# Six slots of the last layer: three for loads and three for turned cells, in place of four and two

### Which function is being tuned?

```python
def _L3_gnn_ref(x, edge_row, edge_col, edge_val, weight, bias):
    support = x @ weight
    msgs = edge_val[:, None] * support[edge_col]
    out = jax.ops.segment_sum(msgs, edge_row, num_segments=x.shape[0])
    return out + bias
...
h = jnp.maximum(_layernorm(x, axis=-1), 0.0)
x = x + _L3_gnn_ref(h, src, dst, edge_weight, L3_gnn_weight, L3_gnn_bias)
```

### What does the change do?

Slot 1 of the six moves from the row slots to the cell slots. The number of cell slots, `TURNS`, goes from 2 to 3 with it, and the length of `ROW_SLOTS` from 4 to 3; the waits in `load_to_turn`, `turn_slot` and `use_slot` are computed from these two numbers. Loads, transposes and matmuls are the same in number, size and order.

```diff
     SLOTS = 6
-    TURN_SLOTS, ROW_SLOTS = (2, 3), (4, 5, 0, 1)
+    TURN_SLOTS, ROW_SLOTS = (1, 2, 3), (4, 5, 0)
     SLOT = 8 * BANK
```

### What did one profiled run look like?

The page is one execution under the profiler, slowest core; times in us unless marked ns, Lnnn a source line. Parts: engine busy times, 40 slices in busy tenths (PEclk is TensorE's granted clock), DMA queues, the critical chain, the costliest instruction groups (busy, mean ns, idle before and its releaser), DMA issues.

```text
span 2012.5 us, 28723 instructions
## 1 busy us (share of the span) xinstructions
PE 1254.6 (62%) x7844; PEld 1023.6 (51%) x7845; DVE 985.2 (49%) x2889; ACT 199.4 (10%) x390; POOL 1264.5 (63%) x1381
## 2 busy tenths in 40 slices
PE   5465555555454546767677774999965005599678
PEld 2355455554454446767666664999921001244323
DVE  8666566566565334444444444777550000002788
ACT  3000000000000012121212120111100000001100
POOL 0677677777777777777777777777787777000000
PEclk8677677777786655555555555999877557899799
DMA  5754545556520222222223231000246006689497
GB/s 141 237 150 150 174 149 168 158 150 186 177 65 6 54 65 78 77 78 79 76 76 82 72 81 29 1 0 0 71 190 261 0 0 261 214 336 408 176 421 307
DMA packets 154645, 272.07 MB, mean 135 GB/s; under 512 B 44030, under 2 KB 100154, under 8 KB 151546
## 3 DMA queue, kind: packets, MB, share of 16 engines
q1 hardware_dynamic: 111322, 229.57, 31.7%
q0 software_dynamic: 40064, 41.32, 9.4%
q10 hardware_dynamic: 3232, 0.82, 0.2%
HBM read 215.32 MB, written 56.29 MB: 135 GB/s over the span
## 4 chain that ended last, share of the span: by engine, by line
POOL 44%; issue 23%; PE 15%; DMA 10%; DVE 4%; ACT 1%; POOLq 1%; SPq 1%; ACTq 0%; DVEq 0%
POOL rings L736 24%; POOL pairs_by_src L753 18%; PE acc L1035 7%; PE acc L987 6%; DMA rings<-relation_rows,idx_ring 4%; DMA rings<-attention_rows,idx_ring 4%; DVE big L1826 2%; ACT big L901 1%; DMA relation_rows<-big 1%; DMA big<-pairs_by_src 1%; POOL fed_val L744 1%; DMA pairs_by_src<-fed_val,fed_idx 1%; POOL fed_idx L745 0%; PE acc L1285 0%; PE acc L993 0%
## 5 line engine op out<-in xcount | busy, mean ns | idle before, releaser
L987 PE MATMUL acc<-rings 128*65 128x128 f32 x3328 | 478.5, 308 | 261.4 <-DMA rings<-relation_rows,idx_ring 251.6
L987 PEld LDWEIGHTS acc<-rings 128*65 128x65 f32 x3328 | 417.8, 158 | 280.5 <-issue 267.5
L736 POOL DMA_INDIRECT rings<-relation_rows,idx_ring x416 | 419.4, 1008 | 189.1 <-issue 180.0
L753 POOL DMA_INDIRECT pairs_by_src<-fed_val,fed_idx x416 | 423.2, 1017 | 132.1 <-issue 122.3
L1029 PE MATMUL acc<-attend_mem,rings 128*128 x1664 | 368.1, 423 | 183.5 <-DVE rings L1367 183.5
L736 POOL DMA_INDIRECT rings<-attention_rows,idx_ring x416 | 393.0, 945 | 132.2 <-issue 118.2
L1029 PEld LDWEIGHTS acc<-attend_mem,rings 128*128 128x128 f32 x1664 | 358.8, 332 | 193.1 <-issue 193.1
L1035 PE MATMUL acc<-big,attend_mem 128*64 128x512 f32 x700 | 173.0, 629 | 166.5 <-DMA big<-pairs_by_src 166.4
L1035 PEld LDWEIGHTS acc<-big,attend_mem 128*64 128x64 f32 x700 | 57.0, 144 | 260.8 <-DMA big<-pairs_by_src 177.4
L1425 DVE TENSOR_SCALAR rings<-iota_bf,col_local,score 128x256 f32<-128x256 bf16 x416 | 140.7, 410 | 44.4 <-PE acc L987 42.9
L1680 DVE TENSOR_TENSOR rings<-acc,rings 128x512 f32<-128x512 f32 x52 | 36.0, 692 | 247.5 <-DMA rings<-attention_rows,idx_ring 247.5
(11 more groups left out here) (279 smaller groups left out, 913.7 us busy)
## 6 DMA issues: line engine op xcount, KB each, us to landing
big<-pairs_by_src SPq DMA_DIRECT2D x54, 2048.0 KB, 12.8
pairs_by_src<-zeros SPq DMA_DIRECT2D x24, 1792.0 KB
big<-key_rows SPq DMA_DIRECT2D x52, 512.0 KB, 4.4
rings<-local_rows SPq DMA_DIRECT2D x52, 256.0 KB, 3.3
big<-pairs_by_src SPq DMA_DIRECT2D x12, 1024.0 KB, 10.8
rings<-relation_rows,idx_ring POOLq DMA_INDIRECT x416
pairs_by_src<-fed_val,fed_idx POOLq DMA_INDIRECT x416
rings<-attention_rows,idx_ring POOLq DMA_INDIRECT x416, 2.5
```

The costliest lines, as they stand in the source:

```text
L736: pool.indirect_dma_start(ring[h][:, u, 0:width], None, table, bass.IndirectOffsetOnAxis(ap=idx_ring[h][:, u:u + 1], axis=0),).then_inc(ga ...
L753: pool.indirect_dma_start(pairs_by_src, bass.IndirectOffsetOnAxis(ap=fed_idx[:, h, u:u + 1], axis=0), fed_val[:, h, u:u + 1], None).then_i ...
L987: m = pe.matmul(node_sums[:, bass.ds(at[u] * P + w * P, P)], rows[h][:, u, :], onehot[h][:, u, w * P:(w + 1) * P], start=False, stop=False ...
```

### How fast was the old version?

| what | value |
|---|---|
| median of three runs | 2010.28 us |
| the profiled execution's own time | 2014.38 us |
| its span | 2012.5 us |
| PE, DVE, POOL busy | 1254.6, 985.2, 1264.5 us |
| the last layer's transposes, L1826 | x28, 96.2 us busy, DVE idle before them 11.6 us |
| the first transpose starts, the last full group's ends | 1898.49, 2000.6 us |
| loads of the last layer, L594 | x28, issued at 1846.2 to 2000.6 us |

### What was predicted before the run?

The prediction took the last layer's load loop as the bound, 18.0 to 18.3 us a group against 17.2. Five groups lose 4 to 5 us, the last returns about 1: 3 to 4 us more, 2013.8 us, range 2010.5 to 2017.5.

### Did it help?

New time over old: 1.0038, so close to no change.

With the change the kernel takes 2021.89 us (median of 18 runs, 2014.35 to 2027.5) against 2012.95 us for the kernel before (median of 18 runs beside them, 2007.43 to 2021.09). The ratio is 1.0038 with a 95% interval of 1.0024 to 1.0051, that is 4.8 to 10.3 us slower. The profiled execution has a span of 2020.2 us.

What follows compares the result with a forecast made beforehand.

Steps and rivals of the forecast that it cites:

- That the wait for TensorE would go: Last layer, each full group: a third cell slot takes away VectorE's idle 1.6 to 1.9 us before turning the next "mid".
- That the loads would not let that be gained: Last layer: loads near their limit, 425 GB/s at DMA share 1.00, keep a group from falling from 17.22 to 15.6 us.
- The rival in the prediction: Last layer: transfers well above 425 GB/s, VectorE bounds groups at 15.6 us, kernel about 2001 us; faster by over 0.3%: 0.06.
- the time from the issue of "first" to its landing: Last layer, each full group: fixed 3.7 to 4.0 us plus a transfer of 4.9 us.
- the right loop: Last layer: turn "high" (4.45 us), load "first" (fixed 3.7 to 4.0, transfer 4.9), transfer "high" (4.9): 18.0 to 18.3 us.
- the first group even: Last layer, first group: two waits on TensorE saved, but its fourth load is issued later and delays those behind; no change.
- the loss on five groups: Last layer, five full groups after the first: each loses 0.8 to 1.1 us, 4 to 5 us together.
- the short last group: End of the last layer: no longer waits 1.6 us for TensorE and gives back about 1 us.

### Why the direction was right and the size wrong

In the last layer a load fills a row slot, VectorE transposes it into a cell slot, and TensorE multiplies the cells. A full node group has four such pieces, in the order "mid", "first", "high" (2 MiB each) and "last" (1 MiB).

**The main cause.** The kernel became 4.8 to 10.3 us slower because the loads of the last layer lost one of their four row slots. With that slot taken away alone, and the two cell slots left as they were, the kernel took 2019.84 us against 2008.73 us, ratio 1.0054 (1.0036 to 1.0072), as slow as with the whole change. With the third cell slot added in other memory, and all four row slots kept, it took 2005.02 us, ratio 0.9982 (0.9971 to 0.9993): the cell slot by itself does no harm. With the change, VectorE idled 21.4 us ahead of its 28 transposes, 20.8 of them for loads, where before it had idled 11.6 us, nearly all for TensorE.

**That the wait for TensorE would go: right.** The prediction held that a third cell slot takes away the 1.6 us in which VectorE waited in each group. In the trace after, only 0.4 us of its waits ahead of a transpose are still put down to TensorE:

```profile
DVE big L1826 <- DMA big<-pairs_by_src: 20.8, 15, 4.1
...
DVE big L1826 <- PE acc L1035: 0.4, 1, 0.4
```

**That the loads would not let that be gained: right.** It read 425 GB/s and a DMA share of 1.00 as the loads' limit. With a seventh slot, four for loads and three for cells, VectorE's waits in the full groups were for loads, and a full group still took 17.2 to 17.5 us at 424 to 428 GB/s. With half of the bytes of each load left out of the changed kernel, the group fell to 15.50 us and the kernel to 1997.08 us, while the same halving left the kernel before at 2008.18 against 2008.73 us; 15.50 us is VectorE's own pace, and the 11.1 us between the two are what the change would gain with cheap loads. The rival in the prediction, loads that could run well above 425 GB/s and a time of 2001 us, is thereby refuted. On the ceiling, the Trainium skill (DMA: Bandwidth & Descriptors, Bandwidth) puts 16 ports at 435 GB/s, and gives about 358 GB/s as what each core gets from HBM when both cores of its domain stream. The traces agree with the first, as no window of a full group passed 428 GB/s; this kernel runs on one core, and the second did not bind it.

**The step that failed: the time from the issue of "first" to its landing.** The prediction forecast 18.0 to 18.3 us for a full group, and the trace shows 19.2 to 20.5 us, 19.8 on average. It named the right loop: "high" is turned, which lets the next "first" be loaded; behind it "high" lands, and is turned. Of the three terms two were right: 4.9 us from the landing of "first" to that of "high", and 4.5 us to turn it. The third, the time from the issue of "first" to its landing, it put at 8.6 to 8.9 us, a load that meets an empty queue. It was 11.1, 10.2, 9.8 and 10.4 us in the four groups, 10.4 on average. Here are the first, second and fourth of these loads in the trace after:

```profile
L594 SPq DMA_DIRECT2D big<-pairs_by_src x1: 328/328/328, 1926.2 to 1926.2; - x1
DMA to landing us min/median/max: 11.1/11.1/11.1
...
L594 SPq DMA_DIRECT2D big<-pairs_by_src x1: 328/328/328, 1946.7 to 1946.7; - x1
DMA to landing us min/median/max: 10.2/10.2/10.2
...
L594 SPq DMA_DIRECT2D big<-pairs_by_src x1: 328/328/328, 1985.5 to 1985.5; - x1
DMA to landing us min/median/max: 10.4/10.4/10.4
```

The queue was not empty: "mid" had been issued 4.9 us earlier and was still on its way for another 6.2, 3.7, 4.6 and 3.1 us. Take the group in which "mid" was issued at 1941.8 and landed at 1950.4: "first" could not be expected before 1950.4 + 4.9 = 1955.3, which is 8.6 us after its issue at 1946.7, and it landed at 1956.9. A lone load can't explain it: with a single row slot, where each load met an empty queue, it took 8.2 us on average.

So 1.6 us of this example are more than either bound gives, its own 8.2 us or the 4.9 us behind the load ahead. In the four groups, in order, the larger of the two bounds is 11.1, 8.6, 9.5 and 8.2 us, 9.4 on average. The measured times are 0.0, 1.6, 0.3 and 2.2 us above it. So of the 1.5 to 1.8 us that the term was too small, 0.5 to 0.8 us are the load ahead, and about 1 us has a cause that stays open. It was large in the two groups where "first" was issued 3.1 and 3.7 us before "mid" landed, and small where that was 4.6 and 6.2 us; the traces don't show why. The rate falls with it: 373 to 382 GB/s with a DMA share of 0.95 to 0.97, which is under 400 GB/s even for the busy time. The Trainium skill (DMA: Bandwidth & Descriptors, Why a DMA increments its semaphore by 16 and not by 1) says that the up to 16 engines of one DMA finish independently of each other and a load counts as landed only when the last one is done; engines that run dry at different times would cost so, but no run here tells the engines apart.

**The bookkeeping of the rest.** The forecast had the first group even, and it was 0.5 us slower up to the second "high". It put the loss on five groups, 0.8 to 1.1 us each; it was four periods of 2.6 us, 10.2 us. It expected the short last group to give back 1 us; from the last "high" on it took 0.9 us more. The two waits for TensorE there, 1.6 and 0.5 us, gave way to one of 2.2 us for a load, so nothing came back. Nor is that wait on the chain that ended last, which runs over TensorE: after its idle time ahead of "first", 3.6 us, TensorE had a granted clock of 0.68 while it did the 16 matmuls of "first", which took 5.35 us. In the kernel before it had idled 0.67 us, the clock was 1.00 and the same 16 matmuls took 3.65 us, 1.7 us less, which more than covers the 0.9 us. The rows of the chains before (first) and after (second):

```profile
1994.16 3.65 PE acc L1035 x16
...
2000.41 5.35 PE acc L1035 x16
```

In sum the trace has 11.6 us where 3 to 4 were forecast, and the timed runs 7.6 us by the ratio, with an interval from 4.8. The forecast time was 8.1 us too low; 2.7 us of that are no fault of the sum, for the kernel before took 2012.95 us in the runs beside the changed one, and the forecast had started from 2010.28 us.

### What carries over to other kernels?

When one pool of buffers is split between the stage that loads and the stage that computes, look first at which of the two has slack. Here the DMA share stood at 1.00. A slot added for compute then won 3 us of the layer's 114, and a slot taken from the loads cost at once: with four, three, two and one row slots a group took 17.3, 19.8, 25 to 26 and 45 to 47 us. When such a loop is summed, don't take the time of a load on an idle queue for each step; carry the landing of the load ahead along, and allow for more where the queue nearly runs dry (up to 2.2 us a load of "first" here).

### What did the runs show of the hardware?

- With a single row slot each load ran alone: loads of 2 MiB took 8.2 us and of 1 MiB 5.3 us from issue to landing, so the second MiB cost 2.9 us (means of 17 and of 6), while queued loads of 2 MiB landed 4.9 us apart. The Trainium skill (DMA: Bandwidth & Descriptors, Anatomy of one DMA) fits a DMA issued by GpSimd as 2.0 us and the bytes at 436 GB/s. By that fit, an estimate of 6.8 us for 2 MiB and 4.4 us for 1 MiB, both lone loads here, issued by SyncE, would be quicker than they were; the measured times decide.
- With four row slots, and two or three loads always under way, a full group ran at 424 to 428 GB/s. With three, and now and then a single load under way, it fell to some 380, and with two the windows show 281 to 293 GB/s.
- With loads waiting for each other the time from issue to landing rose (from 10.5 us to 13.0 us with the seventh slot) while the kernel became no slower: it was queueing. What counts is whether VectorE waits.
- TensorE's granted clock followed its idle time at the end: after 0.67 us without work 16 matmuls took 3.65 us at a clock of 1.00, the higher of its two levels (2.4 GHz), and after 3.6 us without work the same 16 took 5.35 us at a mean clock of 0.68, part of them at the lower level (1.2 GHz).
